# Last group of a gated cross-attention: bias copied into the gate banks, tanh read from them, last gate in full width, other order of the fillers

**Profile.** One profiled execution on the slowest core, in us unless ns is written; L12 is line 12 of the kernel. 1 busy time (PEld: TensorE's weight loads), 2 busy tenths in 40 slices (PEclk: granted clock), 3 DMA queues, 4 the chain that ended last, 5 costly groups with the idle time before them and its releaser, 6 DMA issues.

```text
span 254.9 us, 3908 instructions
## 1 busy us (share of the span) xinstructions
PE 248.4 (97%) x1234; PEld 208.2 (82%) x1234; DVE 197.4 (77%) x382; ACT 119.1 (47%) x295; POOL 25.2 (10%) x71
## 2 busy tenths in 40 slices
PE   8999999999999999999999999999999999999990
PEld 4888888878888888888888888888888888888890
DVE  3879988886789848897679858898488876577485
ACT  3687544542635344562445435353545524352332
POOL 1000001210111101110011101111012100111121
PEclk9999999999999999999999999999999999999997
DMA  6999912427443192524734283532424251311022
GB/s 217 412 399 386 418 64 95 156 82 255 200 148 139 44 359 75 188 82 145 269 101 152 78 298 154 165 123 81 166 81 166 86 189 58 123 44 58 24 82 82
DMA packets 15997, 41.07 MB, mean 161 GB/s; under 512 B 1776, under 2 KB 5616, under 8 KB 14064
## 3 DMA queue, kind: packets, MB, share of 16 engines
q1 hardware_dynamic: 15840, 40.77, 43.3%
q10 hardware_dynamic: 144, 0.13, 0.1%
HBM read 30.67 MB, written 10.22 MB: 160 GB/s over the span
## 4 chain that ended last, share of the span: by engine, by line
PE 95%; issue 2%; DVE 1%; ACT 0%; POOL 0%; POOLq 0%; DVEq 0%
PE ps_gate L826 7%; PE ps_gate L827 7%; PE ps_gate L825 7%; PE ps_gate L821 7%; PE ps_gate L819 7%; PE ps_gate L820 7%; PE ps L819 7%; PE ps L821 7%; PE ps L820 7%; PE ps L885 6%; PE ps L907 6%; PE ps_ctx L825 2%; PE ps_ctx L827 2%; PE ps_ctx L826 2%; PE ps_ctx L820 2%; PE ps_ctx L819 2%
## 5 line engine op out<-in xcount | busy, mean ns | idle before, releaser
L353 ACT ACTIVATE row<-row 128x512 f32<-128x512 f32 x31 | 19.6, 633 | 23.7 <-DVE row L600 18.7
L346 ACT ACTIVATE squares<-row 128x512 bf16<-128x512 f32 x31 | 19.6, 633 | 18.4 <-DVE row L636 18.4
L274 POOL TENSOR_TENSOR safe_sq<-mean_sq,eps 128x1 f32<-128x1 f32 x31 | 5.9, 190 | 220.0 <-ACT squares L346 220.0
L600 DVE TENSOR_TENSOR row<-ps_gate,e_sum 128x512 f32<-128x512 f32 x14 | 9.7, 691 | 22.6 <-PE ps_gate L821 22.6
L819 PE MATMUL ps_gate<-wx_hi,xt_hi 128*128 128x512 f32 (+1 forms) x68 | 26.8, 395 | 0.0
L821 PE MATMUL ps_gate<-wx_hi,xt_lo 128*128 128x512 f32 (+1 forms) x68 | 26.2, 385 | 0.0
L820 PE MATMUL ps_gate<-wx_lo,xt_hi 128*128 128x512 f32 (+1 forms) x68 | 26.0, 383 | 0.0
L644 DVE SCALAR_TENSOR_TENSOR result<-row,inv_rms,gain 128x512 f32<-128x512 f32 x31 | 23.1, 744 | 0.6 <-POOL inv_rms L277 0.6
L340 ACT COPY ps_ctx<-ps_gate 128x512 f32<-128x512 f32 x14 | 8.0, 570 | 33.1 <-PE ps_gate L827 33.1
L636 DVE SCALAR_TENSOR_TENSOR row<-row,x_rows 128x512 f32<-128x512 f32 x31 | 21.4, 690 | 1.0
L819 PE MATMUL ps<-xt_hi,w_hi 128*128 128x512 f32 x56 | 22.1, 394 | 0.0
(11 more groups left out here) (158 smaller groups left out, 577.3 us busy)
## 6 DMA issues: line engine op xcount, KB each, us to landing
x_rows<-x_dram SPq DMA_DIRECT2D x8, 1024.0 KB, 5.3
out_dram<-result SPq DMA_DIRECT2D x31, 256.0 KB, 2.0
xt_raw<-x_t_dram SPq DMA_DIRECT2D x7, 1024.0 KB, 8.6
mt<-mem_t_dram SPq DMA_DIRECT2D x8, 512.0 KB, 3.4
m<-mem_dram SPq DMA_DIRECT2D x8, 512.0 KB, 3.3
blocks_dram<-spare SPq DMA_DIRECT2D x7, 256.0 KB, 2.0
spare<-blocks_dram SPq DMA_DIRECT2D x28, 64.0 KB, 2.0
x_rows<-head_dram SPq DMA_DIRECT2D x4, 384.0 KB, 5.0
```

The source lines that it names most:

```text
L346: act.activation(squares[:, b % 2], row[:, at], ACT.Square, scale=SCALE, accum_out=mean_sq[:, b:b + 1]).then_inc(sq_done, 1)
L353: act.activation(row[:, at], row[:, at], ACT.Tanh, scale=0.5).then_inc(tanh_done, 1)
```

**Timings so far.**

| | us |
|---|---|
| median of 3 runs | 257.48 |
| lowest and highest | 256.69, 257.69 |
| the profiled execution's time | 256.74 |
| span of its profile | 254.9 |
| PE busy | 248.4 (97%) |
| DVE busy | 197.4 (77%) |
| ACT busy | 119.1 (47%) |
| POOL busy | 25.2 (10%) |

**Reference program.**

```python
memory_proj = jnp.einsum('bme,de->bmd', memory, W_mem)
scores = jnp.einsum('bnd,bmd->bnm', hidden_states, memory_proj) / jnp.sqrt(jnp.float32(D))
attn = jax.nn.softmax(scores, axis=-1)
memory_context = jnp.einsum('bnm,bmd->bnd', attn, memory_proj)
gate_input = jnp.concatenate([hidden_states, memory_context], axis=-1)
gate = jax.nn.sigmoid(jnp.einsum('bnf,df->bnd', gate_input, W_gate) + b_gate)
fused = hidden_states + gate * memory_context
return _rmsnorm(fused, norm_w)
```

**Patch.** All of it lies in the last group. ScalarE copies the bias into the gate banks of batch 2 (`seed_early`) and batch 3 (`seed_last`), the gate products add onto it, and tanh reads the bank. VectorE's bias additions for these two batches are gone. The last gate is in one bank and full width; its context stays in halves. Batch 2's gate moves to bank `ps[0]`, its context to `ps[2]`, with its first chunk ahead of the seventh pair product. On VectorE `bias_on_u4` now stands ahead of both scalings of the group before.

```diff
--- before.py
+++ after.py
@@ -110,8 +110,8 @@
         ps_gate = [bank("ps_gate0"), bank("ps_gate1")]
         ps_ctx = [bank("ps_ctx0"), bank("ps_ctx1")]
         ps_alpha, ps_beta, ps_gamma, ps_delta, ps_eps = ps_ctx[0], ps_gate[1], ps_gate[0], ps_ctx[1], ps[0]
-        early_gate, early_ctx = ps[2], ps[3]
-        last_gate, last_ctx = [ps_gate[1], ps[0]], [ps_ctx[1], ps[1]]
+        early_gate, early_ctx = ps[0], ps[2]
+        last_gate, last_ctx = ps_gate[0], [ps_ctx[1], ps[3]]
 
 
         ld_head = [sem(f"ld_head{c}") for c in range(DC)]
@@ -138,6 +138,7 @@
         sum_done, s_hi_done, s_lo_done = sem("sum_done"), sem("s_hi_done"), sem("s_lo_done")
         p1_made, p5_made, u2_made, u3_made = sem("p1_made"), sem("p5_made"), sem("u2_made"), sem("u3_made")
         seed1_done, seed2_done = sem("seed1_done"), sem("seed2_done")
+        early_seed_done, last_seed_done = sem("early_seed_done"), sem("last_seed_done")
         e_bias_done, e_sum_done = sem("e_bias_done"), sem("e_sum_done")
         a_hi_done, a_lo_done = sem("a_hi_done"), sem("a_lo_done")
 
@@ -389,18 +390,30 @@
                 split_a(g, (2, 3))
                 split_sums(g, 0)
                 seed_beta(g, 0)
+                seed_early(g)
                 square(g - 1, GB - 1)
                 seed_delta(g, 0)
                 tanh(g, 0)
+                seed_last(g)
                 square(g, 0)
                 tanh(g, 1)
-                tanh(g, 2, 2)
+                tanh_of(early_gate, 2, B - 1)
                 square(g, 1)
                 square(g, 2, 2)
-
-            def tanh_half(h, cols):
-                act.wait_ge(z_done, B + h)
-                act.activation(row[:, 1, cols], row[:, 1, cols], ACT.Tanh, scale=0.5).then_inc(tanh_done, 1)
+                act.wait_ge(out_done, B - 2)
+                tanh_of(last_gate, 1, B)
+
+            def seed_early(g):
+                act.wait_ge(e_bias_done, 2 * g)
+                act.copy(early_gate[:, :], bias[:, :]).then_inc(early_seed_done, 1)
+
+            def seed_last(g):
+                act.wait_ge(z_done, GB * g + 1)
+                act.copy(last_gate[:, :], bias[:, :]).then_inc(last_seed_done, 1)
+
+            def tanh_of(bank, at, gates):
+                act.wait_ge(gate_made, gates)
+                act.activation(row[:, at], bank[:, :], ACT.Tanh, scale=0.5).then_inc(tanh_done, 1)
 
             def square_half(cols):
                 act.wait_ge(fused_done, B)
@@ -479,8 +492,6 @@
                 slots(2 * h + 1, 1, loads=h + 2)
             slots(NG - 2, 0, split=False)
             last_slots(NG - 1)
-            for h, cols in enumerate(HALVES):
-                tanh_half(h, cols)
             square_half(HALVES[0])
             act.wait_ge(sq_done, B)
             act.wait_ge(constants, 3)
@@ -551,12 +562,12 @@
                 dve.wait_ge(a_hi_done, GB * g + b + 1)
                 lo(a_lo[:, b], a_of(b), a_hi[:, b]).then_inc(a_lo_done, 1)
 
-            def add_bias(g, b, reuse=True, bank=None, at=None):
+            def add_bias(g, b, reuse=True):
 
                 if reuse:
                     dve.wait_ge(out_done, GB * g + b - 1)
                 dve.wait_ge(gate_made, GB * g + b + 1)
-                dve.tensor_tensor(row[:, at or b % 2], (bank or ps_gate[b % 2])[:, :], bias[:, :], ALU.add).then_inc(z_done, 1)
+                dve.tensor_tensor(row[:, b % 2], ps_gate[b % 2][:, :], bias[:, :], ALU.add).then_inc(z_done, 1)
 
             def sum_pair(g, j):
 
@@ -647,14 +658,9 @@
             def last_batch():
 
                 b = GB - 1
-                dve.wait_ge(out_done, B - 2)
+                finish(NG - 1, GB - 2, at=2)
+                dve.wait_ge(tanh_done, B)
                 for h, cols in enumerate(HALVES):
-                    dve.wait_ge(gate_made, B + h)
-                    dve.tensor_tensor(row[:, 1, cols], last_gate[h][:, cols], bias[:, cols], ALU.add).then_inc(z_done, 1)
-                    if h == 0:
-                        finish(NG - 1, GB - 2, at=2)
-                for h, cols in enumerate(HALVES):
-                    dve.wait_ge(tanh_done, B + h)
                     dve.wait_ge(ctx_made, B + h)
                     dve.scalar_tensor_tensor(out=row[:, 1, cols], in0=row[:, 1, cols], scalar=1.0,
                                              in1=last_ctx[h][:, cols], op0=ALU.add, op1=ALU.mult).then_inc(u_done, 1)
@@ -761,14 +767,13 @@
                 fuse(g - 1, GB - 1, 1 - p, before)
                 split_a(g, 3)
                 bias_on_p5(g, 0)
+                bias_on_u4(g, 0)
                 finish(g - 1, GB - 2)
-                bias_on_u4(g, 0)
                 finish(g - 1, GB - 1)
                 add_pair(g, 0)
                 weigh(g, 0)
                 fuse(g, 0, p, loads)
                 add_pair(g, 1)
-                add_bias(g, 2, reuse=False, bank=early_gate, at=2)
                 weigh(g, 1)
                 fuse(g, 1, p, loads)
                 finish(g, 0)
@@ -969,34 +974,34 @@
                 pe.wait_ge(seed2_done, 2 * g + j)
                 onto(ps_delta[:, :], (a_hi[:, 2 * j + 1, 1], a_lo[:, 2 * j + 1, 1]), (tc_hi[:, 3], tc_lo[:, 3])).then_inc(ctx_made, 1)
 
-            def gate_a(g, b, bank=None):
+            def gate_a(g, b):
 
                 pe.wait_ge(a_lo_done, GB * g + b + 1)
                 for k in range(EC):
-                    last = product((bank or ps_gate[b % 2])[:, :], (a_hi[:, b, k], a_lo[:, b, k]),
+                    last = product(ps_gate[b % 2][:, :], (a_hi[:, b, k], a_lo[:, b, k]),
                                    (wa_hi[:, k], wa_lo[:, k]), False, k == EC - 1)
                 last.then_inc(gate_made, 1)
 
-            def context(g, b, bank=None, free=True):
-                if free:
-                    pe.wait_ge(u_done, GB * g + b - 1)
+            def add_gate_a(b, bank):
+
                 for k in range(EC):
+                    last = onto(bank[:, :], (a_hi[:, b, k], a_lo[:, b, k]), (wa_hi[:, k], wa_lo[:, k]))
+                last.then_inc(gate_made, 1)
+
+            def context(g, b, bank=None, chunks=range(EC)):
+                for k in chunks:
                     last = product((bank or ps_ctx[b % 2])[:, :], (a_hi[:, b, k], a_lo[:, b, k]),
                                    (wt_hi[:, k], wt_lo[:, k]), k == 0, k == EC - 1)
-                last.then_inc(ctx_made, 1)
+                    if k == EC - 1:
+                        last.then_inc(ctx_made, 1)
 
             def last_batch(p):
                 b, n = GB - 1, B - 1
-                pe.wait_ge(z_done, n - 1)
+                pe.wait_ge(last_seed_done, 1)
+                for c in range(DC):
+                    onto(last_gate[:, :], (xt_hi[:, p, c, b], xt_lo[:, p, c, b]), (wx_hi[:, c], wx_lo[:, c]))
                 pe.wait_ge(a_lo_done, n + 1)
-                for h, cols in enumerate(HALVES):
-                    for c in range(DC):
-                        product(last_gate[h][:, cols], (xt_hi[:, p, c, b], xt_lo[:, p, c, b]),
-                                (wx_hi[:, c, cols], wx_lo[:, c, cols]), c == 0, False)
-                    for k in range(EC):
-                        made = product(last_gate[h][:, cols], (a_hi[:, b, k], a_lo[:, b, k]),
-                                       (wa_hi[:, k, cols], wa_lo[:, k, cols]), False, k == EC - 1)
-                    made.then_inc(gate_made, 1)
+                add_gate_a(b, last_gate)
                 pe.wait_ge(u_done, n - 1)
                 for h, cols in enumerate(HALVES):
                     for k in range(EC):
@@ -1025,10 +1030,10 @@
                 gate_a(0, 0)
                 pe.wait_ge(wt_lo_done, 1)
                 pe.wait_ge(tc_done, 2)
-                context(0, 0, free=False)
+                context(0, 0)
                 stage_scores(1)
                 gate_a(0, 1)
-                context(0, 1, free=False)
+                context(0, 1)
                 pe.wait_ge(tc_lo_done, 2)
                 second_pair(0, 0, first=True)
                 stage_a(1)
@@ -1053,30 +1058,28 @@
 
             def early_gate_x(g, p, chunks):
 
+                pe.wait_ge(early_seed_done, 1)
                 for c in chunks:
-                    product(early_gate[:, :], (xt_hi[:, p, c, 2], xt_lo[:, p, c, 2]),
-                            (wx_hi[:, c], wx_lo[:, c]), c == 0, False)
+                    onto(early_gate[:, :], (xt_hi[:, p, c, 2], xt_lo[:, p, c, 2]), (wx_hi[:, c], wx_lo[:, c]))
 
             def last_slots(g, p):
 
                 gate_x(g, p, 0, range(3))
                 pair_p1(g, 0)
-                pe.wait_ge(a_lo_done, GB * g + 3)
-                early_gate_x(g, p, range(1))
+                gate_x(g, p, 0, range(3, DC))
                 pair_p5(g, 0, last=True)
-                early_gate_x(g, p, range(1, 2))
                 pair_p6(g, 0)
                 pair_p2(g, 0)
-                early_gate_x(g, p, range(2, 3))
+                pe.wait_ge(a_lo_done, GB * g + 3)
+                context(g, 2, early_ctx, range(1))
```

(9 more changed lines are left out.)

**Forecast.** TensorE bounds the last group up to its last matmul, then the VectorE and ScalarE chain after the last gate sets the end. Weighing 0.5 us earlier, containing TensorE's 0.2, gives -0.5 us: 257.0 us, range 256.2 to 257.8.

**Effect.** Run time stayed within half a per cent, down by 0.16%.

| | before | after |
|---|---|---|
| median, us | 257.07 (256.43 to 257.69, 22 runs) | 256.61 (255.97 to 257.04, 22 runs) |
| ratio of the times | 1 | 0.9984, 95% interval 0.9977 to 0.9990 |
| the profiled execution's time | 256.74 | 256.69 |
| from the last batch's first matmul to ScalarE's last scaling, in the trace | 8.69 | 8.26 |

The change saves 0.16%, 0.41 us of 257.07 by the ratio (interval 0.26 to 0.59), and 0.43 us in the trace's tail.

A forecast was written before the change was run, and what follows sets the result against it.

The forecast's parts named there:

- The path by which TensorE would wait for the copies: Seventh or fourth pair product: seeds late behind ScalarE's early copy, TensorE waits about 1.5 us, giving 258.5 us; slower 0.04.
- the sum: Last group's tail: weighing and everything behind it 0.5 us earlier, with TensorE's 0.2 us contained in it; total -0.5 us.

The follow-up runs named there:

- the last batch's part alone: Kernel before with only the last batch's gate in one seeded bank, full width, tanh from the bank; batch 2 and filler order old: 256.69 us against 257.06, ratio 0.9987.

**Why the prediction was right.**

The measured gain was 0.16% (257.07 to 256.61 us; interval of the ratio 0.9977 to 0.9990). Forecast were 0.5 us, a gain of 0.2% and below half a per cent. The trace shows 0.43 us in the tail, which runs from the start of the last batch's first matmul to the start of the last scaling. The forecast time, 257.0, had started from a median of 257.48 in three runs; in 22 runs the kernel before has 257.07, which is why the measured 256.61 lies 0.4 us below the forecast while the gain does not differ by that. That the median gained just what the tail did, 0.41 and 0.43 us, can be partly luck: from kernel to kernel of this series the time ahead of the last batch (median less tail) differs by up to 0.4 us, for a reason that no run shows.

The main cause: weighing, the first VectorE step that needs the last gate, starts 0.45 us earlier (5.07 instead of 5.52 us behind the last batch's first matmul). It has two parts of equal size.

- 0.23 us come from TensorE. The gate in full width takes 4.08 instead of 4.31 us, so the first half of the context is complete at 4.96 instead of 5.19. With the gate put back in halves, in seeded banks, weighing started at 5.31, and the tail grew by 0.24 us.
- 0.22 us come from VectorE. Before, weighing began 0.33 us behind the end of the context's first half, since batch 2's scaling and the second half of the bias addition stood in front of it; now it begins 0.11 us behind. With batch 2's part of the change and the new fillers alone, the last gate still in halves and its bias still added by VectorE, weighing also started at 5.31, and the tail was 0.20 us shorter than before.

The bias in the gate's bank is what makes the full width affordable. With the last bias added by VectorE again, and nothing else undone, weighing started 0.67 us later than in the new kernel and the kernel took 257.46 us, more than the 257.06 of before. With the gate in halves the same seed brought nothing (tails of 8.50 us with it and 8.49 without).

Point by point:

- Forecast: the full-width gate ends 0.2 us earlier, worked out as 4.31 less 18 times 0.23. Measured: it took 4.08 us, so 0.23. It reaches the end in full: with the last gate in halves again the tail grew by 0.24 us, and the kernel took 256.97 us, 0.36 above the new one. The forecast computed 0.17 from a rounded pace; the two rows of the new trace give 4.08/18 = 0.2267 us for one full-width matmul, against 4.31/36 = 0.1197 for a half.
- Forecast: tanh starts at the gate's end and takes 0.63, and the context's first half is ready at the same moment. Measured: tanh took 0.60 us and ended at 248.57; the context's sixth matmul ended at 248.59. Weighing started at 248.70, which is 248.32 on the clock of the trace before (the last batch began 0.38 us later here). Forecast was 248.3.
- Forecast: the second half of the bias addition had stood behind batch 2's scaling, and with the additions gone weighing begins at 248.3. The first is true, but the forecast stopped there. The scaling itself, at 247.77 to 248.52, would have held weighing until 248.44, so that 248.3 did not follow from the steps that were worked out. The scaling had to move forward, and it did, by 0.92 us (from 4.52 to 3.60 behind the last batch's first matmul), since batches 0, 1 and 2 all came earlier on VectorE. How much of this is batch 2's missing addition and how much the new order was not separated. That step is worth 0.11 us: with the last batch's part alone, the scaling stayed at 4.52, weighing began directly behind it at 5.19, and the tail was 8.37 instead of 8.26. The forecast time of weighing held by this step, which is luck in its sum.
- Forecast: batch 2's gate ends 0.7 us later, but its weighing waited for VectorE anyway. Measured: the gate ended 0.51 us ahead of the last batch's first matmul instead of 1.20, so 0.69 later, and its weighing still began earlier, 0.29 us behind that matmul instead of 1.43.
- Forecast: the two bias copies cost no stall of TensorE. Measured: the early copy ended at 233.66, 1.4 us after the fifth pair product and ahead of the matmul at 234.79 that needs it. The two additions that the seventh pair product waits for ended at 233.76, and it began at 234.11. The late copy ended at 238.98, long before the last gate. TensorE went without a gap: the 60 matmuls from the first pair product to the last batch took 13.60 us, 13.61 before. The path by which TensorE would wait for the copies did not open.
- Forecast: the sum is 0.5 us. Measured: 0.43 in the trace. The forecast took weighing from 248.77 to 248.3, 0.47, and rounded it up.

The parts of the change do not add. The last batch's part alone shortens the tail by 0.32 us, batch 2 and the fillers alone by 0.20, both by 0.43. Either alone takes away the wait of weighing behind the second addition, and then runs into the next limit: VectorE's scaling in the first, TensorE's half-width gate in the second. One thing stays open: batch 2 and the fillers alone shortened the tail by 0.20 us, but that kernel took 257.18 us against 257.06; the difference lies ahead of the last batch. In its trace 0.19 of 0.26 us were there at 16 us, before anything that was altered, and neither scatter nor another cause was shown.

Why the gain is small: the changed tail is 8.7 us of 257. Ahead of it TensorE is busy nearly without a gap (97% of the span), and the change takes only 18 of its 1234 matmuls away.

**What to carry to other kernels.**

An addition of a constant behind a matmul group can be taken off the path by copying the constant into the bank beforehand on an idle engine, if the following function reads the bank directly. Here this was worth 0.66 us of tail with a full-width gate and nothing with the gate in halves, where the context's products on TensorE set the start of the next step either way. Splitting a product in halves buys overlap of the stages behind it at a price per matmul, so once the stage that needed the overlap is gone, the split should be tried again in full width. When a wait is removed from a path, list everything else on that engine that would hold the same step at its new time: here a scaling did, and only a second part of the change moved it.

**What the runs showed of the hardware.**

Two half-width matmuls took 2 x 0.1197 us, one of full width 0.2267, at the full granted clock (1.00 between 243 and 248 us in the traces before and after): about 0.013 us of each matmul does not depend on its width (worked out: 0.2394 - 0.2267). The 18 extra matmuls of the halved gate cost 0.23 to 0.24 us. The Trainium skill, page "TensorE: Matmul & The Clock Gate", section "Wait — 56ns, not 53.3ns?", gives about 2.5 ns of fixed cost per matmul; this case's float32 parts, each with a weight load of its own, show about 13 ns, and the measurement decides.

GpSimd's root of batch 1 in the last group took 1.03 us, where 29 of the 31 roots of this trace took 0.55. GpSimd's and VectorE's timelines after:

```profile
241.04 0.55 POOL L278 TENSOR_TENSOR inv_rms<-safe_sq,power 128x1 f32<-128x1 f32 x1
...
244.70 1.03 POOL L278 TENSOR_TENSOR inv_rms<-safe_sq,power 128x1 f32<-128x1 f32 x1
246.16 0.41 POOL L275 TENSOR_TENSOR safe_sq<-mean_sq,eps 128x1 f32<-128x1 f32 x1 [0.42 <-ACT squares L347]
```

```profile
244.63 0.69 DVE L647 SCALAR_TENSOR_TENSOR row<-row,x_rows 128x512 f32<-128x512 f32 x1
245.77 0.75 DVE L655 SCALAR_TENSOR_TENSOR result<-row,inv_rms,gain 128x512 f32<-128x512 f32 x1 [0.44 <-POOL inv_rms L278]
```

The long root began at 244.70, inside VectorE's addition of x (244.63 to 245.32), which reads two tensors in SBUF, and VectorE then idled 0.44 us for it. The small addition at 246.16 took 0.41 instead of 0.19 us, inside VectorE's scaling from 245.77 to 246.52. The same two durations came in every run with the new order of batch 2 (1.02 to 1.03, and 0.41), and in neither kernel with the old one, where batch 1's root (from 245.20 in the trace before) took 0.55. The old order has another long root: one from 232.66 took 1.05 us, inside VectorE's scaling from 232.56 to 233.30. In every kernel a root near 38 us took 0.87, inside VectorE's product of two SBUF tensors. However long it was, each of these roots ended 0.40 to 0.42 us behind the end of the VectorE instruction inside which it had begun. The Trainium skill, page "GPSIMD Engine Reference", section "1. Specifications", says that GpSimd shares its SBUF interfaces with VectorE and contends with instructions that have two SBUF inputs; the trace agrees with that by position, and no run here isolates it. It lay off the path: with the scaling at 3.60, weighing still waited 0.72 us for TensorE's context.
